# Loading TensorE's address registers once for each 32 chunks of the matrix build

### What does this kernel compute?

```
src = jnp.concatenate([edge_index[0], loop])
dst = jnp.concatenate([edge_index[1], loop])
...
deg = jax.ops.segment_sum(ones, dst, num_segments=num_nodes)
dinv = jnp.where(deg > 0, jax.lax.rsqrt(deg), 0.0)
norm = dinv[src] * dinv[dst]
h = x @ W
msg = h[src] * norm[:, None]
out = jax.ops.segment_sum(msg, dst, num_segments=num_nodes)
```

### What was edited?

TensorE's two sets of registers grow from 8 to 32. A load fetches 32 addresses into the set that isn't in use, after every fourth window (w = 3 and w = 7 of a turn), where a load of 8 stood in every window. The place of the load within a window stays. The padding of `slots_i` grows so that the last load reads inside it.

```diff
-        slots_i, places_i = place([J + WINDOW], i32), place([WINDOWS], i32)
+        slots_i, places_i = place([J + 4 * WINDOW], i32), place([WINDOWS], i32)
...
-                dve.memset(slots_i[one, J:J + WINDOW], 0)
+                dve.memset(slots_i[one, J:J + 4 * WINDOW], 0)
...
-                regs = [[pe.alloc_register(f"slot{b}_{u}") for u in range(WINDOW)] for b in range(2)]
-                pe.load(regs[0], slots_i[0:1, 0:WINDOW])
+                AHEAD = 4
+                regs = [[pe.alloc_register(f"slot{b}_{u}") for u in range(AHEAD * WINDOW)] for b in range(2)]
+                pe.load(regs[0], slots_i[0:1, 0:AHEAD * WINDOW])
...
-                        reg = regs[w % 2]
+                        reg = regs[w // AHEAD % 2][w % AHEAD * WINDOW:(w % AHEAD + 1) * WINDOW]
...
-                        pe.load(regs[(w + 1) % 2], slots_i[0:1, bass.ds(k * TURN + (w + 1) * WINDOW, WINDOW)])
+                        if w % AHEAD == AHEAD - 1:
+                            pe.load(regs[(w // AHEAD + 1) % 2], slots_i[0:1, bass.ds(k * TURN + (w + 1) * WINDOW, AHEAD * WINDOW)])
```

### Where does the old version spend its time?

One profiled execution on the slowest core, in us unless ns is written; L12 is line 12 of the kernel. 1 busy time (PEld: TensorE's weight loads), 2 busy tenths in 40 slices (PEclk: granted clock), 3 DMA queues, 4 the chain that ended last, 5 costly groups with the idle time before them and its releaser, 6 DMA issues. The chain is left out here.

```text
span 6683.5 us, 111988 instructions
## 1 busy us (share of the span) xinstructions
PE 4908.8 (73%) x39613; PEld 3953.4 (59%) x39614; DVE 2824.2 (42%) x7375; ACT 2251.3 (34%) x3242; POOL 2234.5 (33%) x2179
## 2 busy tenths in 40 slices
PE   7447777747799999779999978999935999950000
PEld 5324444436688888668888867888833666530000
DVE  8866666665677777444343421000051111111116
ACT  1136565623434433443433344333311232210000
POOL 0010000000345454235545420000007777777761
PEclk9975555556899999989999999999957999975555
DMA  0023433321223223222322323333342222241113
GB/s 14 16 86 154 173 156 171 159 97 65 72 76 82 75 77 79 66 74 75 80 76 78 79 71 87 103 98 101 87 143 57 57 51 56 51 127 17 17 44 123
DMA packets 302112, 563.40 MB, mean 84 GB/s; under 512 B 79937, under 2 KB 213160, under 8 KB 294713
## 3 DMA queue, kind: packets, MB, share of 16 engines
q1 hardware_dynamic: 229914, 531.29, 24.7%
q0 software_dynamic: 69536, 14.71, 3.1%
q10 hardware_dynamic: 2304, 12.58, 0.5%
HBM read 315.30 MB, written 243.46 MB: 84 GB/s over the span
## 5 line engine op out<-in xcount | busy, mean ns | idle before, releaser
L1267 PE MATMUL psum<-arena 128*128 128x256 bf16 x21609 | 2491.2, 274 | 117.5 <-ACT arena L1283 74.3
L1267 PEld LDWEIGHTS psum<-arena 128*128 128x128 bf16 x21609 | 2070.8, 98 | 360.3 <-ACT arena L1283 78.6
L689 POOL DMA_INDIRECT sorted<-arena x1024 | 1028.6, 1005 | 2526.8 <-POOLq L687 1530.2
L1794 POOL DMA_INDIRECT arena<-table,arena x1024 | 1080.1, 1055 | 312.1 <-issue 312.1
L1283 ACT COPY arena<-arena 128x1568 bf16<-128x1568 bf16 x588 | 867.0, 1499 | 520.7 <-PE psum L1267 346.4
L986 ACT CAST arena<-psum 128x1568 f32 x392 | 574.7, 1466 | 428.1 <-PE psum L972 428.1
L965 PE MATMUL psum<-arena 128*128 128x196 bf16 x3136 | 618.6, 355 | 0.7 <-DVE arena L939 0.7
L965 PEld LDWEIGHTS psum<-arena 128*128 128x128 bf16 x3136 | 356.8, 123 | 113.6 <-DVE arena L939 0.8
L1858 DVE COPY arena<-arena 128x4 f32<-128x4 f32 x16 | 2.9, 184 | 995.1 <-DMA arena<-table,arena 995.1
L1782 POOL DMA_INDIRECT spread<-node_feat,arena x49 | 49.3, 1006 | 1107.9 <-POOLq L149 1093.3
L653 DVE TENSOR_TENSOR arena<-psum,arena 128x392 f32<-128x392 f32 x128 | 72.5, 567 | 817.6 <-PE psum L612 817.6
(11 more groups left out here) (324 smaller groups left out, 5248.9 us busy)
## 6 DMA issues: line engine op xcount, KB each, us to landing
arena<-adjacency SPq DMA_DIRECT2D x588, 392.0 KB
adjacency<-arena SPq DMA_DIRECT2D x49, 3136.0 KB
y_dram<-arena SPq DMA_DIRECT2D x196, 128.0 KB, 1.7
arena<-y_dram SPq DMA_DIRECT2D x28, 896.0 KB, 11.7
table<-arena SPq DMA_DIRECT2D x21, 896.0 KB
sorted<-arena POOLq DMA_INDIRECT x1024
arena<-table,arena POOLq DMA_INDIRECT x1024
arena<-in_x_dram SPq DMA_DIRECT2D x2, 6144.0 KB
```

The source lines that it names most:

```text
L689: pool.indirect_dma_start(out=rows[:, :], out_offset=bass.IndirectOffsetOnAxis(ap=row_u[:, r:r + 1], axis=0), in_=stage[:, r, :], in_offse ...
L1267: last = pe.matmul(to, cells_bf[:, s_ * NB + c, :], part[:, c, :], start=c == 0 and i == 0, stop=c == NB - 1 and i == 2)
L1794: pool.indirect_dma_start(out=slot_of(i)[:, r, 0:EW], out_offset=None, in_=table2[:, :], in_offset=bass.IndirectOffsetOnAxis(ap=idx2_all[: ...
```

### How fast was the old version?

| what | us |
|---|---|
| time, median of 3 runs | 6682.49 (6681.05 to 6686.13) |
| the profiled execution's time | 6685.31 |
| its span | 6683.5 |
| first to last L972, the whole build | 415.0 to 1370.9 |
| L965, 3136 products: busy | 618.6 |
| L972, 392 products: TensorE's idle time before them | 485.4 to "issue", 93.7 to ScalarE's L986 |
| L986, 392 copies: busy, idle before them | 574.7, 428.1 |
| L936, 392 compares: idle before them | 339.4 |

### What was predicted before the run?

The build was paced by ScalarE's copy and the carried product, 2.09 us a window, plus exposed loads: 4.8 us a turn against 2.42, 49 times 2.3, or 110 us more. Forecast 6790 us, 6620 to 6860.

### Did it help?

Slower: a run takes 2.0% more time than it did.

The changed kernel takes 6812.73 us (6811.44 to 6818.52), the kernel before 6683.88 us (6681.05 to 6686.13) on the same chip: a ratio of 1.0195 with a 95% interval of 1.0177 to 1.0212, 129 us slower. The profiled execution has a span of 6816.7 us. The build, from the first to the last carried product, grew from 955.9 us (415.0 to 1370.9) to 1082.1 us (416.0 to 1498.1); these 126 us are nearly all of it. The granted clock of TensorE over the build was 0.69 after and 0.54 before, between its two levels of 1.2 and 2.4 GHz (0.5 and 1.0) both times, so the longer build is not the work of a lower clock.

A forecast was written before the change was run, and what follows sets the result against it.

The forecast's parts named there:

- The pace is set by ScalarE's copy and the carried product, 2.09 us a window: Build: ScalarE copies a window in 1.47 us, the carried product follows, the next copy starts 0.63 us after the last.
- The excess of windows 1 to 3 is the load of 8, late beside the store: Kernel before, windows 1 to 3: 0.78, 1.02 and 0.84 us of excess, from loads about 1 us late.
- A load's time grows with what it fetches: Loads of windows 3 and 7 after the change: each fetches four times as much and was taken to last longer.
- Some 3.7 us exposed in window 3, 1.2 in window 7: Changed turn: window 3's load passes 3 us beside the store, about 0.8 behind it; window 7's load is quiet.
- 4.8 us a turn against 2.42, 110 us more: Build: exposed load time a turn after the change against the excess before, 49 times 2.3 us.
- The 0.37 us at the step into the next turn stays: Step from one turn into the next: 0.37 of the 3.0 us of excess, not removed by the change.
- 119 us are the most that can be won: Build before: an excess of 2.42 us a turn over 49 turns, the upper limit of any gain.
- The rival: a load's time is one latency whatever its length, 6612 us: Only window 3 pays its 1 us, 1.4 us a turn fall away; no separate chance, faster 0.33.
- Most of the price, before and after, is the load's meeting with the store: Windows beside the store: about 1 us a load before; after, some 3.7 us of 4.8 a turn in window 3.

### Why was the prediction right, and where it missed?

The prediction was 6790 us, 6620 to 6860, slower with a chance of 0.60; 6812.73 was measured. In what follows a window is eight products and one carried product, a turn is eight windows, and the build is 49 turns.

The main cause is the length of a single load of registers. In the traces TensorE's sequencer starts nothing else while it fetches registers: in a window whose load of 32 met a running store the carried product began 0.2 us after the load's end, although all else that it needs was done 4.3 us earlier. The sequencer comes to the load about 0.5 us before the products ahead of it are done, and some 0.7 us of a load are covered, once for each load. One load of 8 took 0.59 us and vanished; one of 32 took 2.14 us and lengthened its window by 1.4 us even with nothing beside it. With all stores moved behind the build, the two long loads a turn made the build 953.0 us and the eight short ones 828.9. With the sets of 32 registers kept but loaded by eights, the kernel took 6679.78 us against 6678.52 before, nothing lost. The time in loads hardly changed: in one turn of each trace, eight loads before sum to 7.75 us (0.59 five times, 1.44, 1.79, 1.56) and two after to 6.92 (2.13 and 4.79). What fell is the cover, from 4.7 us a turn (7.75 less the 3.01 by which the turn exceeded eight windows of 2.09) to 1.4 us (6.92 less 5.50, the excess of the two windows with a load).

The Trainium skill, page "Perfetto Trace Analysis", section "Sequencer Loop", says that engine instructions are pushed into a queue, while a control instruction starts executing in the sequencer's ucode. The trace agrees: it shows the load on the sequencer, and the product that the load holds up does not use its values, and still waits, 4.40 us in window 3.

Point by point:

- *The pace is set by ScalarE's copy and the carried product, 2.09 us a window.* It held in the six windows of the turn after that have no load, and with the loads taken out of the turns.
- *The excess of windows 1 to 3 is the load of 8, late beside the store.* It held. In these windows the load took 1.44 to 1.79 us, and with the loads taken out they ran at 2.00 to 2.09 beside the same store. The prediction had inferred the load from an idle time alone; the load's own row was in the trace.
- *A load's time grows with what it fetches.* This was an assumption, and it decided the direction. It held: 0.59 us for 8 registers, 2.14 for 32.
- *Some 3.7 us exposed in window 3, 1.2 in window 7.* Undersized: 4.09 (6.18 less 2.09) and 1.41, together 0.6 us a turn or 29 us more. The load of window 3 began 5.35 us after window 0's carried product, not 5.9, and passed 3.3 us beside the store and 1.5 behind it, where 3 and 0.8 were forecast.
- *4.8 us a turn against 2.42, 110 us more.* The sum is misadded: 3.7 and 1.2 are 4.9, and 49 times the difference of 2.48 is 122 us, or about 6804 us. The build grew by 2.58 us a turn, 126 us. That the two lie so close is in part luck, as the exposed loads were undersized by 0.6 us a turn and the next step missed by 0.37 the other way.
- *The 0.37 us at the step into the next turn stays.* This step failed. In the turn after, window 0 takes 2.08 us. Before, it was the load of window 0 standing behind products that had started late; without a load there the late start is absorbed. With all stores moved behind the build but the loads of 8 kept it is still there, one window of 2.46 us in eight (888.09 to 890.55 us). This gave back about 18 us (49 times 0.37) against the undersized loads.
- *119 us are the most that can be won.* It failed in the same step: without loads the build is 152.8 us shorter. Besides the 0.37 us, some windows took 2.00 us: the carried product took 0.26 us in them instead of 0.34. The granted clock over that build was 0.67, over that of before 0.54; over two windows of 2.00 us (883.44 to 887.44) it was 0.86, mostly the level of 2.4 GHz, and over the three of 2.09 ahead of them (877.18 to 883.44) 0.55, mostly that of 1.2 GHz, with TensorE busy 89% in both.
- *The rival: a load's time is one latency whatever its length, 6612 us.* It failed with the 2.14 us of a load of 32.
- *Most of the price, before and after, is the load's meeting with the store.* The meeting is real, but its price nearly cancels: with the stores moved behind the build the first kernel gained 127 us and the changed one 129, and the change cost 124 us without any store beside a load.

### What carries over to other kernels?

Before several small register loads are joined into a large one, find out what hides the small ones: here each was covered by 0.7 us of products already queued, and that cover comes once for each load, while the time of a load goes with the registers it fetches. Fewer instructions won nothing. What there was to win lay in the length of the loads beside the store: with the stores moved away the build with loads of 8 was 127 us shorter, of the 153 that it gained with no loads in the turns at all. Whether the load would be hidden at another place in the window was not tried. An idle time put down to "issue" ahead of a product is worth one question by the source line of the register load in front of it: the trace has its duration.

### What did the runs show of the hardware?

A load's time by its registers: 0.59 us for 8 and 2.14 us for 32, so about 0.065 us for each further register (1.55 us over 24), an estimate that takes the growth between these two sizes as even.

A DMA store out of SBUF lengthens register loads, not engine work. A load of 8 took 1.44 to 1.79 us beside the store and never over 0.60 us when the stores came after the build; in the kernel without loads in the turns the carried products beside the store kept their 0.26 to 0.34 us, ScalarE's copies their 1.47 us, and both their pace. The Trainium skill, page "SBUF — State Buffer", section "SBUF: two separate sides", says that engine ports and DMA ports can't contend with each other, and that contention is met on the shared port of GpSimd and VectorE or on the DMA side. For the engines' work on tensors the traces agree. The register load behaves like something on the DMA side, but that is an inference: no run here shows which port it takes.

The whole price of that collision was 127 us in the kernel before and 129 us in the changed one, though one has three loads a turn beside the store and the other a single long one. That the two prices are so near was measured, and no run shows a reason for it.
